# A four-layer graph network on one core: 25 row blocks in place of 26 in two table stages, and layer 3's attention columns formed in layer 2's node stage

### What is the reference?

```python
edge_index = jnp.stack([src, dst])
x = _layernorm(x + _L0_gnn_ref(x, L0_gnn_weight, edge_weight1, src, dst, edge_type_16), axis=-1)
x = _layernorm(x + _L1_gnn_ref(...), axis=-1)
x = _layernorm(x + _L2_gnn_ref(x, edge_index, edge_attr_64, ...), axis=-1)
x = _layernorm(x + _L3_gnn_ref(x, edge_index, L3_gnn_W, L3_gnn_att_src, L3_gnn_att_dst, L3_gnn_bias), axis=-1)

# layer 0: one 256x256 weight for each of 16 relations, then a row by (relation, source) for every edge
transformed = jnp.einsum('ni,rio->rno', h, weight)
msg = transformed[rel_type, src] * norm
out = jax.ops.segment_sum(msg, dst, num_segments=h.shape[0])

# layer 2: messages of relu([h[src], h[dst], edge_attr] @ eW1 + eb1) @ eW2 + eb2, summed by target, then a node MLP
# layer 3: attention
h = (x @ W).reshape(N, HEADS, OUT_CH)
a_src = jnp.einsum('nhc,hc->nh', h, att_src)
a_dst = jnp.einsum('nhc,hc->nh', h, att_dst)
```

### What was edited?

The transform and layer 2's table stage run 25 windows: twelve loop passes of two windows and one more window in straight-line code. The relation table and the source message table are 25 windows long; the target table stays at 26, and its last block is stored once more from the last window's rows. Layer 3's weights and attention vectors are loaded at the start of layer 2's node stage, and DVE forms the attention columns there, ahead of pair 6 of 13. The tile that holds them stays allocated all along, and some temporary tiles of earlier stages use its space (not shown: `x_onehot` and `rest`).

```diff
 # transform_by_relation
-        split = sb("split", [P, 2, NT], I32)
+        split = st.gat[:, 0:2 * NT].bitcast(I32).rearrange("p (h t) -> p h t", h=2)
 # SP, PE and ACT of the stage alike
-            with pe.Fori(0, HW) as it:
+            with pe.Fori(0, HW - 1) as it:
                 for h in range(2):
+                    transform_window(it, h)
+            transform_window(HW - 1, 0)
             pe.wait_ge(downs_set, 1)
-            pe.wait_ge(out_dve, (NW + 1) * (PAIRS // 2))
+            pe.wait_ge(out_dve, (NL + 1) * (PAIRS // 2))
 # DVE of the stage
-            for h in range(2):
-                evacuate(HW - 1, h)
-                for q in range(AT_ONCE * (2 * HW - 8 + h), min(AT_ONCE * (2 * HW - 7 + h), 2 * NG)):
-                    fetch_visit(q)
+            evacuate(HW - 1, 0)
+            for q in range(AT_ONCE * (2 * HW - 8), 2 * NG):
+                fetch_visit(q)
             dve.wait_ge(moved, 4 * NG)
 # layer2_tables: SP, ACT, DVE and PE alike, twelve passes and one window
+            with sp.Fori(0, HW - 1) as it:
+                for h in range(2):
+                    store_rows(it, h)
+            store_rows(HW - 1, 0)
+            sp.dma_start(st.dst_rows[NL * P:NP, :], rows[:, 0, HID2:2 * HID2]).then_inc(stored[0], 16)
 # layer2_nodes
+        product_w = sb("product_w", [P, KC, 2, D])
+        @block.sync
+        def _(sp):
+            sp.dma_start(st.gat_w[:, :, 0:D], ins["L3_W"].rearrange("(c k) f -> k c f", k=P)).then_inc(att_in, 16)
+            sp.dma_start(st.gat_att[:, 0, :], ins["L3_att_src"].rearrange("h c -> (h c)").partition_broadcast(P)).then_inc(att_in, 16)
+            sp.dma_start(st.gat_att[:, 1, :], ins["L3_att_dst"].rearrange("h c -> (h c)").partition_broadcast(P)).then_inc(att_in, 16)
+            def attention_columns():
+                dve.wait_ge(att_in, 48)
+                for k in range(KC):
+                    last = dve.tensor_tensor(product_w[:, k, :, :], st.gat_w[:, k, 0:D].unsqueeze(1).broadcast_to([P, 2, D]),
+                                             st.gat_att[:], ALU.mult)
+                link(last)
+                for k in range(KC):
+                    last = dve.tensor_reduce(st.gat_w[:, k, D:D + 2 * HEADS],
+                                             product_w[:, k, :, :].rearrange("p s (a c) -> p (s a) c", c=CH), AX.X, ALU.add)
+                link(last)
             for p in range(PAIRS):
+                if p == PAIRS // 2:
+                    attention_columns()
 # layer3_nodes
-        w, att, product_w = sb("w", [P, KC, D + 2 * HEADS]), sb("att", [P, 2, D]), sb("product_w", [P, KC, 2, D])
+        w = st.gat_w
-            sp.dma_start(w[:, :, 0:D], ins["L3_W"].rearrange("(c k) f -> k c f", k=P)).then_inc(loaded, 16)
...
-            pe.wait_ge(w_set, KC)
-            dve.wait_ge(loaded, 48)
...
 # build
-        st.src_rows = rows("message_src_table", HID2)
+        st.src_rows = nc.dram_tensor("message_src_table", [NL * P, HID2], F32, kind="Internal").ap()
-        st.rel_rows = nc.dram_tensor("relation_table", [NP * RELS, D], F32, kind="Internal").ap()
+        st.rel_rows = nc.dram_tensor("relation_table", [NL * P * RELS, D], F32, kind="Internal").ap()
+        columns = D // P * (D + 2 * HEADS)
+        st.gat = sb("gat", [P, columns + 2 * D])
```

More of the change, by code:

```diff
@@ L380, in _, with load_window @@
                 sp.dma_start(to[:], ins[name]).then_inc(rows_in, 16)
-            with sp.Fori(0, HW) as it:
+            def load_window(it, h):
+                sp.wait_ge(paired, PAIRS * (2 * it + h) + PAIRS)
+                sp.dma_start(x_t[:, h, :, :],
+                             ins["x_t"].rearrange("(c k) n -> k c n", c=KC)[:, :, bass.ds((2 * it + h) * P, P)]
+                             ).then_inc(x_in[h], 16)
+            with sp.Fori(0, HW - 1) as it:
                 for h in range(2):
[L384 to L387, removed]
+                    load_window(it, h)
+            load_window(HW - 1, 0)
             sp.dma_start(st.x[:].rearrange("p (w f) -> p w f", w=NW),
@@ L399, in _, with transform_window @@
             pe.sem_inc(paired, 2 * PAIRS)
-            with pe.Fori(0, HW) as it:
-                for h in range(2):
[L402 to L410, removed]
+            def transform_window(it, h):
+                pe.wait_ge(x_in[h], 16 * it + 16)
+                for b in range(PAIRS):
+                    pe.wait_ge(st.rel_loaded[b], 16)
+                    pe.wait_ge([out_act, out_dve][b % 2], (2 * it + h) * (PAIRS // 2) + b // 2 + 1)
+                    for k in range(KC):
+                        last = pe.matmul(banks[b][:], x_t[:, h, k, :], st.rel_weights[:, b, :, k, :],
+                                         start=(k == 0), stop=(k == KC - 1))
+                    last.then_inc(paired, 1)
+            with pe.Fori(0, HW - 1) as it:
+                for h in range(2):
+                    transform_window(it, h)
+            transform_window(HW - 1, 0)
             pe.wait_ge(downs_set, 1)
-            pe.wait_ge(out_dve, (NW + 1) * (PAIRS // 2))
+            pe.wait_ge(out_dve, (NL + 1) * (PAIRS // 2))
             pe.matmul(banks[PAIRS - 1][:, 0:1], ones[0:NG, :], downs[:], start=True, stop=False)
@@ L430, in _, with store_window @@
             act.sem_inc(stored[1], 16)
-            with act.Fori(0, HW) as it:
-                for h in range(2):
[L434 to L442, removed]
-            for h in range(2):
-                act.wait_ge(stored[h], 16 * (HW + 1))
+            def store_window(it, h):
+                act.wait_ge(stored[h], 16 * it + 16)
+                for b in range(0, PAIRS, 2):
+                    act.wait_ge(paired, PAIRS * (2 * it + h + 2) + b + 1)
+                    act.activation(rows[:, h, 2 * D * b:2 * D * (b + 1)], banks[b][:], ACT.Copy).then_inc(out_act, 1)
+                act.wait_ge(out_act, (2 * it + h + 2) * (PAIRS // 2))
+                act.wait_ge(out_dve, (2 * it + h + 2) * (PAIRS // 2))
+                act.sem_inc(turn, 1)
+                act.dma_start(st.rel_rows.rearrange("(n r) f -> n (r f)", r=RELS)[bass.ds((2 * it + h) * P, P), :],
+                              rows[:, h, :]).then_inc(stored[h], 16)
+            with act.Fori(0, HW - 1) as it:
+                for h in range(2):
+                    store_window(it, h)
+            store_window(HW - 1, 0)
+            act.wait_ge(stored[0], 16 * (HW + 1))
+            act.wait_ge(stored[1], 16 * HW)
         @block.vector
@@ L525, in edge_keys @@
                 link(dve.tensor_single_scalar(split[:, 1, :], st.dst_row[:], FINE.bit_length() - 1, ALU.arith_shift_right))
-                link(dve.tensor_copy(split_f[:], split[:]))
+                link(dve.tensor_copy(split_f[:], split))
                 dve.scalar_tensor_tensor(out=st.src_key[:, 0:NT], in0=split_f[:, 1, :], scalar=float(P), in1=split_f[:, 0, :],
@@ L677, in layer0_edges @@
         near_hot, fold = sb("near_hot", [P, RING, REACH]), sb("fold", [P, 2, P])
-        slots, x_onehot = sb("slots", [P, 2, D + 4]), sb("x_onehot", [P, GROUP, P])
+        slots = sb("slots", [P, 2, D + 4])
+        x_onehot = st.gat[:, 0:GROUP * P].rearrange("p (k n) -> p k n", k=GROUP)
         keys = sb("keys", [P, BODY // TURN, TURN, 2, 2, VISITS])
@@ L1049, in layer1_convolutions @@
         few_counts = sb("few_counts", [P, SLOTS, NL, P], BF16)
-        whole, rest = sb("whole", [P, SCRATCH, D]), sb("rest", [P, SCRATCH, D])
+        whole = sb("whole", [P, SCRATCH, D])
+        rest = st.gat[:, 0:SCRATCH * D].rearrange("p (s f) -> p s f", s=SCRATCH)
         summed, turned, hidden, back = psum("summed"), psum("turned"), psum("hidden"), psum("back")
@@ L1484, in layer2_tables @@
         w_nodes, b1 = sb("w_nodes", [P, 2 * KC, HID2]), sb("b1", [P, HID2])
+        loaded = sem("loaded")
         x, x_t, rows = sb("x", [P, 2, D]), sb("x_t", [P, 2, KC, P]), sb("rows", [P, 2, 2 * HID2])
         turned, of_src, of_dst = psum("turned"), psum("of_src"), psum("of_dst")
-        loaded, x_set, x_turned, x_t_set, src_sum, dst_sum, src_out, dst_out, cleared = (
-            sem(n) for n in ("loaded", "x_set", "x_turned", "x_t_set", "src_sum", "dst_sum", "src_out", "dst_out", "cleared"))
+        x_set, x_turned, x_t_set, src_sum, dst_sum, src_out, dst_out, cleared = (
+            sem(n) for n in ("x_set", "x_turned", "x_t_set", "src_sum", "dst_sum", "src_out", "dst_out", "cleared"))
         stored = [sem("stored0"), sem("stored1")]
@@ L1496, in _, with store_rows @@
             sp.dma_start(b1[:], ins["L2_eb1"].partition_broadcast(P)).then_inc(loaded, 16)
+            def store_rows(it, h):
+                sp.wait_ge(src_out, 2 * it + h + 3)
+                sp.wait_ge(dst_out, 2 * it + h + 3)
+                here = bass.ds((2 * it + h) * P, P)
+                sp.dma_start(st.src_rows[here, :], rows[:, h, 0:HID2]).then_inc(stored[h], 16)
+                sp.dma_start(st.dst_rows[here, :], rows[:, h, HID2:2 * HID2]).then_inc(stored[h], 16)
```

(103 more changed lines are left out.)

### Where does the old version spend its time?

How to read it: one execution, slowest core, us unless ns; L and a number is a source line. 1 busy time by engine, 2 the same in 40 slices (tenths; PEclk the granted TensorE clock), 3 DMA queues, 4 the chain that set the end, 5 groups by cost and what they waited for, 6 DMA issues and landing times. The chain is left out here.

```text
span 3238.8 us, 53034 instructions
## 1 busy us (share of the span) xinstructions
PE 2527.4 (78%) x11615; PEld 1232.2 (38%) x11675; DVE 1764.9 (54%) x4817; ACT 958.3 (30%) x2100; POOL 1257.4 (39%) x1243
## 2 busy tenths in 40 slices
PE   5999966767659999998699999989958945644440
PEld 2444422222226666653233333358842212322220
DVE  3444476777764232221288888844446766644447
ACT  1222145555542110002255555533210002111114
POOL 0000067777740000001267777721108005777770
PEclk9999967777769999999899999999989975555555
DMA  4444534444442222323588888820027533333331
GB/s 142 165 165 165 208 122 136 144 140 144 133 133 72 72 82 82 102 72 121 194 261 263 263 263 264 264 77 1 1 58 214 134 82 104 92 100 99 99 98 41
DMA packets 190209, 434.69 MB, mean 134 GB/s; under 512 B 50620, under 2 KB 90563, under 8 KB 186580
## 3 DMA queue, kind: packets, MB, share of 16 engines
q0 software_dynamic: 69056, 205.60, 21.4%
q1 hardware_dynamic: 109748, 163.93, 15.8%
q10 hardware_dynamic: 11104, 61.94, 4.7%
HBM read 332.09 MB, written 99.25 MB: 133 GB/s over the span
## 5 line engine op out<-in xcount | busy, mean ns | idle before, releaser
L1641 POOL DMA_INDIRECT l2e_from_src<-message_src_table,src x392 | 378.9, 967 | 275.1 <-POOLq L1637 104.0
L730 POOL DMA_INDIRECT l_ring<-relation_table,src_type x392 | 393.8, 1005 | 127.1 <-issue 80.0
L1815 PE MATMUL l2e_edge_sum<-l2e_w_mix,l2e_mix 128*128 128x512 f32 x776 | 360.7, 608 | 27.1 <-DVE l2e_mix L1680 25.8
L408 PE MATMUL rel_pair<-rel_weights,rel_x_t 128*128 128x512 f32 x832 | 360.0, 596 | 21.7 <-DMA rel_x_t<-in_x_t 21.7
L2598 POOL DMA_INDIRECT l3a_near_ring<-attention_table,src x196 | 212.3, 1083 | 304.6 <-PE l3a_bank L2758 181.7
L1650 ACT ACTIVATE l2e_hidden<-l2e_hidden 128x512 f32<-128x512 f32 x392 | 242.3, 630 | 251.6 <-DVE l2e_hidden L1721 249.4
L1721 DVE TENSOR_TENSOR l2e_hidden<-l2e_edge_sum,l2e_from_src 128x512 f32<-128x512 f32 x392 | 256.3, 687 | 9.7 <-PE l2e_edge_sum L1815 3.5
L408 PEld LDWEIGHTS rel_pair<-rel_weights,rel_x_t 128*128 128x128 f32 x832 | 159.0, 191 | 221.9 <-issue 221.9
L1815 PEld LDWEIGHTS l2e_edge_sum<-l2e_w_mix,l2e_mix 128*128 128x128 f32 x776 | 140.3, 190 | 248.6 <-issue 155.2
L1512 POOL MEMSET acc<- 128x13312 f32 x1 | 11.2, 11192 | 528.0 <-POOLq L1030 528.0
L2598 POOL DMA_INDIRECT acc<-attention_table,src x168 | 188.3, 1121 | 51.2 <-issue 51.2
(11 more groups left out here) (438 smaller groups left out, 4267.8 us busy)
## 6 DMA issues: line engine op xcount, KB each, us to landing
relation_table<-acc ACTq DMA_DIRECT2D x26, 2048.0 KB, 6.5
l_few_counts<-adjacency_table SPq DMA_DIRECT2D x50, 416.0 KB, 3.2
adjacency_table<-l_counts SPq DMA_DIRECT2D x25, 800.0 KB
l_few_counts<-adjacency_table SPq DMA_DIRECT2D x50, 384.0 KB, 3.8
l3a_row_bytes<-edge_byte_table SPq DMA_DIRECT2D x98, 192.0 KB, 3.4
l2e_dst_all<-dst_by_group_table SPq DMA_DIRECT2D x98, 128.0 KB
l2e_mix<-in_edge_attr_t SPq DMA_DIRECT2D x98, 128.0 KB
l2e_w_mix<-message_dst_table SPq DMA_DIRECT2D x98, 128.0 KB
```

The source lines that it names most:

```text
L408: last = pe.matmul(banks[b][:], x_t[:, h, k, :], st.rel_weights[:, b, :, k, :], start=(k == 0), stop=(k == KC - 1))
L730: pool.indirect_dma_start(ring[:, t % RING, :], None, st.rel_rows, bass.IndirectOffsetOnAxis(ap=st.src_type[:, t:t + 1], axis=0)).then_inc ...
L1641: pool.indirect_dma_start(from_src[:, k, :], None, st.src_rows, bass.IndirectOffsetOnAxis(ap=st.src[:, t:t + 1], axis=0)).then_inc(src_in[ ...
L1815: pe.matmul(edge_sum[k][:], mix[:, h, k * P:(k + 1) * P], w_mix[:, h, :], start=True, stop=True).then_inc(attr_summed, 1)
```

### How long did it take before?

| | us |
|---|---|
| median of 3 runs | 3248.55 |
| lowest, highest | 3244.77, 3251.34 |
| profiled execution, its own time | 3240.28 |
| span of its trace | 3238.8 |

### What was expected?

Three stretches, each bounded otherwise: PE paces the transform but DVE ends it, PE is busy in layer 2's tables and waits in layer 3. 5.1 + 3.5 + 6.2 - 0.3 = 14.5 us, less 1.5, gives 3235.5 us, between 3228 and 3243.

### Faster or slower?

Change in run time: -0.44%.

| | before | after |
|---|---|---|
| median, us | 3245.19 (6 runs) | 3231.0 (6 runs) |
| lowest, highest | 3243.75, 3251.34 | 3228.69, 3236.53 |
| span of the profiled execution | 3238.8 | 3228.9 |

The ratio is 0.9956, with a 95% interval of 0.9944 to 0.9969: 14.2 us less.

The account below looks back on a forecast made before the run.

Parts of the forecast that it names:

- the transform's term: End of the transform: one 13.7 us PE window goes, DVE's sixteen visits stay behind it, so some 5 us (5.1) are kept.
- the allowances of 0.3 and 1.5: 0.3 us for four DVE operations in layer 2's node stage, 1.5 us for engines leaving a loop for straight-line code.
- the tables' term: Layer 2's tables: one window of 3.9 us goes, the extra store costs 0.4 us to issue, about 3.5 us kept.
- the pace of a visit: Transform's end: sixteen visits with flags take 8.6 + 6.7 us; less is kept if they go at 1.24 us each.
- The attention columns: Layer 3's node stage: PE's 6.15 us wait goes whole; four DVE operations, about 2.6 us, fit layer 2's 2.7 us gap.
- The other side: Layers 0 and 2: moved tables slow 784 row gathers by 0.03 us each, 23.5 us, giving 3259 us; chance of slower 0.04.

### Why was the prediction right, and which terms were off?

The time fell by 14.2 us (ratio 0.9956, 0.9944 to 0.9969) because three waits got shorter, each at the end or the start of a stage: the transform's end came 6.4 us earlier, layer 2's tables took 3.0 us less, and PE's wait of 6.15 us for the attention columns went. Each part put into the kernel before by itself took off 6.2, 2.6 and 5.5 us, 14.3 in all, each known to about 3 us. The forecast was 3235.5 us, 0.4% less, and the measured 3231.0 us lies within its range of 3228 to 3243. Of the 4.5 us between them, 3.4 come from the starting point: the forecast took 13.0 us off a median of three runs, 3248.55, and over six runs that median is 3245.19. That the saving came out within 1.2 us of the forecast is in part luck. In the two traces the three stretches give some 16 us: the transform's term was 1.3 us too small and the allowances of 0.3 and 1.5 did not show, while the tables' term was 0.5 too large. The measured saving, 10.1 to 18.2 us by its interval, can't part 13 from 16.

**The transform: the mechanism was right, and the term too small.** The transform multiplies each window of 128 nodes by the relation weights on PE and stores it with one 2 MB transfer, while DVE makes "visits", each a register load and two small copies. The forecast was that a whole window of 13.7 us goes on PE but only 5.1 us of it is kept, because DVE's sixteen last visits, ten of them hidden before behind the last window, then all stand behind the end. Kept were 6.4 us (layer 0's first copy at 401.47 us against 407.89). Without these visits (their keys set to zero) it started at 393.75, 14.1 us earlier than before, and the run took 3224.5 us. So the visits hold back the other 7.7 us. With them gone the last table store ends the stage, 8.05 us from its issue to layer 0's start. Before the change the two were at a tie: DVE had done at 406.40, and the last store landed 6.3 us behind its issue, which was (timeline of ACT's queue):

```profile
400.07 0.34 ACTq L441 DMA_DIRECT2D relation_table<-acc  x1
```

The forecast had DVE ending the stage before and after; DVE alone ended it only after. The sum doesn't hang on this, as the store moves forward by the whole window.

**What was mis-sized in it was the pace of a visit.** The forecast took 15.3 us for the sixteen with the flags, as ten under the last window and six behind it had needed before; they needed 13.5, and began 0.4 us later. A visit took 0.64 us when no store was moving and 1.05 to 1.24 while the 2 MB store of the last window was under way. Before, the sixteen ran beside two such stores, and beside other transfers during the first; seven of the ten stood 0.87 to 1.34 us apart, and three of the six 1.24. After, only the last store moved, and four of sixteen had the long gap. Timeline of DVE before, one of the long gaps from each group:

```profile
388.21 0.17 DVE L561 COPY visit_keys<-src_key 128x3 f32 x1 [1.06 <-issue]
...
403.41 0.17 DVE L561 COPY visit_keys<-src_key 128x3 f32 x1 [0.96 <-issue]
```

With the visits held until the last store had landed, all sixteen went at 0.64 us.

**Layer 2's tables: right, a little less than forecast.** Forecast were 3.5 us, a window of 3.9 less an issue of 0.4; the stretch from its weight load to the edges' first gather got 3.0 us shorter (115.2 to 112.2), and 3.4 with this part alone. The 3.9 us are a mean over windows that go in pairs: DVE's addition of a first window stands 4.50 us behind the one ahead, that of a second 3.33. The window that went was a second one. Behind the last addition the first gather of the edges came after 5.79 us in place of 5.24, 0.55 more with the extra store.

**The attention columns: right.** The idle of 6.15 us on PE went, and the stretch from layer 3's start to its attention fell from 45.3 to 38.6 us. The rest of that fall is within what two traces differ by: with the transform alone cut, and this stage as before, the stretch was 43.5 us. The forecast that four operations fit into DVE's gap of 2.7 us ahead of a pair's first sum missed by a little: they took 3.1 us, and that sum started 0.38 us late. But PE still had the second window's products to do, and its next step came 4.84 us behind the pair's first transposes, in both kernels. The 0.3 us set aside for it was not needed: the node stage took 220.4 us against 220.2.

**The 1.5 us set aside for engines that leave a loop did not show.** In layer 2's tables the single window's transposes began 1.72 us behind the start of the last products of the pair ahead (1558.53 to 1560.25), and inside the loop before it was 1.71. In the transform the copies of the 25th window ended at 386.48 us against 386.09 before, and at 385.75 with the transform alone cut, so no loss of this size is seen there either.

**The other side.** It was named as later tables at other addresses, with slower gathers in layers 0 and 2. Layers 0 and 1 did take 1056.9 us after the change against 1053.3, but they took 1059.9 in a kernel in which only layer 2's tables were cut and in which no instruction up to there differed, and that kernel's time was no longer for it. Over seven traces this stretch spread from 1053.3 to 1060.3 us. The gathers of layer 0 had a mean of 1.001 us against 1.005, those of layer 2 0.964 against 0.967. No run shows a loss of this kind; the addresses themselves are not seen in the traces.

What stays open is why layer 0, in which nearly all of this spread lies, differs by some 7 us from one execution to the next, and whether the edge stage, 577.0 to 580.8 us over the same traces, has a cause in any of these kernels.

### What carries over to other kernels?

A loop pass that is taken off the busiest engine gives back only what the next engine leaves: list what hides under that pass, and set it behind the pass that is now last; here that turned 13.7 us into 6.4. Price such work from rows with the same traffic beside it, as here a small step with a register load went at 0.64 us alone and at up to 1.24 beside one store. And compare stretches over more than one trace before you call one that the change doesn't touch longer or shorter: here such a stretch spread over 7 us, half of the whole gain.

### What did the runs show of the hardware?

A DVE step made of a register load and two small copies slowed when a 2 MB store moved: the copies kept their 0.17 us, and the gap ahead of them, in which the register load falls, went from 0.36 us to between 0.76 and 0.95. With the store waited for, the gap was 0.36 or 0.37 throughout. That it is the register's read that slows is argued from the program and not shown alone.

DVE and POOL slowed each other where the columns were put: one 128x512 product on DVE took 1.22 us beside POOL's additions and the other, begun 0.14 us ahead of the first of them, 0.68 (both took 0.68 to 0.69 before, with POOL idle), and two of POOL's additions took 1.13 and 1.18 us instead of 0.73. With the columns alone put into the kernel before, the same three took 1.22, 1.13 and 1.18. Instructions on the products after (ns min/median/max):

```profile
L2102 DVE TENSOR_TENSOR l2n_product_w<-gat x2: 681/950/1219, 2251.7 to 2252.3; 128x512 f32<-128x512 f32 x2
```

The Trainium skill, "SBUF — State Buffer", section "Who interferes with whom", says that a DVE instruction with two inputs in SBUF contends with a GpSimd instruction that reads SBUF; the products and the additions are of that kind, and this trace agrees (1.22 us against 0.68, 1.13 and 1.18 against 0.73).
